# Splitting every second probability tile into rounded halves in a column-softmax attention

### What does this kernel compute?

```python
f = jnp.einsum('bnc,cd->bnd', xf, kernel_f[0, 0])      # 16 wide
g = jnp.einsum('bnc,cd->bnd', xf, kernel_g[0, 0])      # 16 wide
hh = jnp.einsum('bnc,cd->bnd', xf, kernel_h[0, 0])     # 128 wide
s = jnp.einsum('bnd,bmd->bnm', g, f)
beta = jax.nn.softmax(s, axis=1)
v = jnp.einsum('bnm,bmc->bnc', beta, hh)
return gamma * v + x
```

### What was edited?

The even tile of each pair is still an exact f32 product. The odd tile's exponentials are split into a rounded high half (ScalarE) and a rounded low half (GpSimd), and so is its scaled h; `split_product` multiplies them with three rounded matmuls, all into the same bank. ScalarE takes over the scaling of h. Chunk 0 of all pairs is summed in a bank of its own, and the other chunks go through three banks. `tok_b` is also allocated after this stage and not before it.

```diff
@@ -94,6 +94,10 @@
     QUARTER = 1024
     QUARTERS = N // QUARTER
     PAIRS = TILES // GROUP
+    HALVES = 4
+    MOVED = CHUNKS - 1
+    BANKS = 3
+    H_RING = 3
     LOADS = [(0, 1), (1, 2), (2, 4), (4, CHUNKS)]
     with ExitStack() as ctx:
         mem = Memory(nc, ctx, "l0")
@@ -106,7 +110,12 @@
         exps = mem.sb("exps", [P, RING, N])
...
-        h_scaled = mem.sb("h_scaled", [P, RING, C])
+        h_scaled = mem.sb("h_scaled", [P, H_RING, C])
+        h_high = mem.sb("h_high", [P, H_RING, C], F32R)
+        h_low = mem.sb("h_low", [P, H_RING, C], F32R)
+        h_odd = mem.sb("h_odd", [P, C])
+        exps_high = mem.sb("exps_high", [P, HALVES, CHUNK], F32R)
+        exps_low = mem.sb("exps_low", [P, HALVES, CHUNK], F32R)
         quarter_max = mem.sb("quarter_max", [P, RING, QUARTERS])
         neg_max = mem.sb("neg_max", [P, RING])
         total = mem.sb("total", [P, RING])
@@ -134,7 +143,8 @@
         neg_ready = mem.sem("neg_ready")
         exp_ready = mem.sem("exp_ready")
         inverse_ready = mem.sem("inverse_ready")
-        h_scaled_ready = mem.sem("h_scaled_ready")
+        h_scaled_ready, h_odd_ready, h_low_ready = mem.sem("h_scaled_ready"), mem.sem("h_odd_ready"), mem.sem("h_low_ready")
+        exps_high_ready, exps_low_ready = mem.sem("exps_high_ready"), mem.sem("exps_low_ready")
         value_made = mem.sem("value_made")
         value_added = mem.sem("value_added")
         block = ctx.enter_context(nc.Block())
@@ -163,6 +173,13 @@
             sp.wait_ge(stacked, 2)
             early.load(sp)
 
+        def moved(pair, c):
+
+            return pair * MOVED + c - 1
+
+        def sum_bank(pair, c):
+            return value_ps[BANKS if c == 0 else moved(pair, c) % BANKS][:, :]
+
         @block.tensor
         def _(pe):
 
@@ -186,14 +203,19 @@
 
                 pe.wait_ge(h_scaled_ready, GROUP * (pair + 1))
                 for c in range(CHUNKS):
-                    i = pair * CHUNKS + c
-
-                    pe.wait_ge(value_added, i + 1)
-                    for k in range(GROUP):
-                        slot = (GROUP * pair + k) % RING
-                        mm = pe.matmul(value_ps[i % 4][:, :], h_scaled[:, slot, :],
-                                       exps[:, slot, c * CHUNK:(c + 1) * CHUNK], start=(k == 0), stop=(k == GROUP - 1))
-                    mm.then_inc(value_made, 1)
+                    i, s = pair * CHUNKS + c, (pair * CHUNKS + c) % HALVES
+                    if c > 0 and moved(pair, c) >= BANKS:
+
+                        pe.wait_ge(value_added, moved(pair, c) - BANKS + 1)
+                    out, first, last = sum_bank(pair, c), c > 0 or pair == 0, c > 0 or pair == PAIRS - 1
+                    pe.matmul(out, h_scaled[:, pair % H_RING, :], exps[:, GROUP * pair % RING, c * CHUNK:(c + 1) * CHUNK], start=first, stop=False)
+                    if c == 0:
+
+                        pe.wait_ge(h_low_ready, pair + 1)
+
+                    pe.wait_ge(exps_low_ready, i + 1)
+                    split_product(pe, out, (h_high[:, pair % H_RING, :], h_low[:, pair % H_RING, :]), (exps_high[:, s, :], exps_low[:, s, :]),
+                                  False, last).then_inc(value_made, 1)
                     yield
 
             def turn(g):
@@ -209,7 +231,7 @@
 
             def turn_out(g):
 
-                pe.wait_ge(value_added, (PAIRS - 1) * CHUNKS + g + 5)
+                pe.wait_ge(value_added, (PAIRS - 1) * MOVED + g + 1)
 
                 pe.wait_ge(out_step, g + 1)
                 for k in range(4):
@@ -290,23 +312,80 @@
                 if g + 2 < CHUNKS:
                     copy_x(g + 2)
                 round_parts(g)
-            for t in range(TILES):
+            def exponentials(t):
+                if t >= TILES:
+                    return
                 slot = t % RING
-                for g in range(t * QUARTERS, min((t + 1) * QUARTERS, CHUNKS)):
-
-                    act.wait_ge(h_made, g + 1)
-                    act.activation(h_tok[:, 4 * g:4 * g + 4, :].rearrange("p t c -> p (t c)"), value_ps[g % 4][:, :], ACT.Copy).then_inc(h_copied, 1)
 
                 act.wait_ge(neg_ready, t + 1)
                 act.activation(exps[:, slot, :], exps[:, slot, :], ACT.Exp, bias=neg_max[:, slot:slot + 1],
                                accum_out=total[:, slot:slot + 1]).then_inc(exp_ready, 1)
 
+            def high_halves(first, end):
+                for i in range(first, min(end, PAIRS * CHUNKS)):
+                    pair, c = divmod(i, CHUNKS)
+                    t = GROUP * pair + 1
+
+                    act.wait_ge(exp_ready, t + 1)
+                    if i >= HALVES:
+
+                        act.wait_ge(value_made, i - HALVES + 1)
+                    act.activation(exps_high[:, i % HALVES, :], exps[:, t % RING, c * CHUNK:(c + 1) * CHUNK], ACT.Copy).then_inc(exps_high_ready, 1)
+
+            def scale_h(t):
+                if t >= TILES:
+                    return
+                pair, odd = divmod(t, GROUP)
+
+                act.wait_ge(inverse_ready, t + 1)
+                out = (h_high if odd else h_scaled)[:, pair % H_RING, :]
+                act.activation(out, h_tok[:, t, :], ACT.Copy, scale=inverse[:, t % RING:t % RING + 1]).then_inc(h_scaled_ready, 1)
+
+            for t in range(GROUP):
+                for g in range(t * QUARTERS, (t + 1) * QUARTERS):
+
+                    act.wait_ge(h_made, g + 1)
+                    act.activation(h_tok[:, 4 * g:4 * g + 4, :].rearrange("p t c -> p (t c)"), value_ps[g % 4][:, :], ACT.Copy).then_inc(h_copied, 1)
+                exponentials(t)
+
+            act.wait_ge(h_copied, CHUNKS)
+            scale_h(0)
+            high_halves(0, 2)
+            scale_h(1)
+            high_halves(2, HALVES)
+            for pair in range(PAIRS):
+                i, t = CHUNKS * pair + HALVES, GROUP * (pair + 1)
+                exponentials(t)
+                high_halves(i, i + 2)
+                scale_h(t)
+                high_halves(i + 2, i + 4)
+                exponentials(t + 1)
+                high_halves(i + 4, i + 6)
+                scale_h(t + 1)
+                high_halves(i + 6, i + 8)
+
+        @block.gpsimd
+        def _(pool):
+            for pair in range(PAIRS):
+                t, s = GROUP * pair + 1, pair % H_RING
+
+                pool.wait_ge(h_scaled_ready, t + 1)
+                pool.tensor_tensor(h_odd[:, :], h_tok[:, t, :], inverse[:, t % RING:t % RING + 1].to_broadcast([P, C]), ALU.mult).then_inc(h_odd_ready, 1)
+
+                pool.wait_ge(h_odd_ready, pair + 1)
+                pool.tensor_tensor(h_low[:, s, :], h_odd[:, :], h_high[:, s, :].bitcast(F32), ALU.subtract).then_inc(h_low_ready, 1)
+                for c in range(CHUNKS):
+                    i = CHUNKS * pair + c
+
+                    pool.wait_ge(exps_high_ready, i + 1)
+                    pool.tensor_tensor(exps_low[:, i % HALVES, :], exps[:, t % RING, c * CHUNK:(c + 1) * CHUNK],
+                                       exps_high[:, i % HALVES, :].bitcast(F32), ALU.subtract).then_inc(exps_low_ready, 1)
+
         @block.vector
         def _(dve):
 
             dve.sem_inc(out_step, 2)
             dve.sem_inc(score_copied, 2)
-            dve.sem_inc(value_added, 4)
 
             dve.wait_ge(fg_in, 32)
 
@@ -324,27 +403,24 @@
                     dve.tensor_reduce(neg_max[:, slot:slot + 1], quarter_max[:, slot, :], AX.X, ALU.max,
                                       negate=True).then_inc(neg_ready, 1)
 
-            def scale_h(t):
+            def invert_total(t):
                 slot = t % RING
 
                 dve.wait_ge(exp_ready, t + 1)
                 dve.reciprocal(inverse[:, slot:slot + 1], total[:, slot:slot + 1]).then_inc(inverse_ready, 1)
 
-                dve.wait_ge(inverse_ready, t + 1)
-                dve.tensor_scalar(h_scaled[:, slot, :], h_tok[:, t, :], inverse[:, slot:slot + 1], None,
-                                  ALU.mult).then_inc(h_scaled_ready, 1)
-
             def add_chunk(pair, c):
-                i = pair * CHUNKS + c
+                if c == 0 and pair < PAIRS - 1:
+                    return
                 out = value[:, c * CHUNK:(c + 1) * CHUNK]
 
-                dve.wait_ge(value_made, i + 1)
-                if pair == 0:
-                    dve.tensor_copy(out, value_ps[i % 4][:, :]).then_inc(value_added, 1)
+                dve.wait_ge(value_made, pair * CHUNKS + c + 1)
+                if pair == 0 or c == 0:
+                    dve.tensor_copy(out, sum_bank(pair, c)).then_inc(value_added, 1)
                 else:
 
-                    dve.wait_ge(value_added, i - CHUNKS + 5)
-                    dve.tensor_tensor(out, out, value_ps[i % 4][:, :], ALU.add).then_inc(value_added, 1)
+                    dve.wait_ge(value_added, moved(pair - 1, c) + 1)
+                    dve.tensor_tensor(out, out, sum_bank(pair, c), ALU.add).then_inc(value_added, 1)
 
             def stack(g):
 
@@ -369,13 +445,12 @@
```

(10 more changed lines are left out.)

### What did one profiled run look like?

One profiled execution on the slowest core, in us unless ns is written; L12 is line 12 of the kernel. 1 busy time (PEld: TensorE's weight loads), 2 busy tenths in 40 slices (PEclk: granted clock), 3 DMA queues, 4 the chain that ended last, 5 costly groups with the idle time before them and its releaser, 6 DMA issues. The chain is left out here.

```text
span 1073.0 us, 13038 instructions; the slowest of 8 cores (1059.3 to 1073.0 us)
## 1 busy us (share of the span) xinstructions
PE 950.0 (89%) x4868; PEld 615.6 (57%) x4868; DVE 673.0 (63%) x1334; ACT 410.7 (38%) x655; POOL 114.2 (11%) x94
## 2 busy tenths in 40 slices
PE   6889999999997899999947677549989999997997
PEld 3533444344444688888724566538967777763444
DVE  2678888889875854444565675546375135567675
ACT  3434444444443422222245353425422133131684
POOL 0000000000000400000021562304054000000000
PEclk9889999999997999999968898859999999998899
DMA  5000000000000000000062222230000000000000
GB/s 105 1 1 0 1 0 1 0 1 1 0 1 26 1 1 1 1 1 1 1 157 59 71 67 65 64 111 2 1 1 1 1 0 1 1 1 0 11 11 20
DMA packets 39006, 21.10 MB, mean 20 GB/s; under 512 B 3104, under 2 KB 38560, under 8 KB 38944
## 3 DMA queue, kind: packets, MB, share of 16 engines
q1 hardware_dynamic: 38400, 20.01, 7.0%
q10 hardware_dynamic: 544, 0.26, 0.1%
HBM read 15.01 MB, written 5.24 MB: 19 GB/s over the span
## 5 line engine op out<-in xcount | busy, mean ns | idle before, releaser
L301 ACT ACTIVATE l_exps<-l_exps,l_neg_max 128x4096 f32<-128x4096 f32 x32 | 118.8, 3712 | 146.2 <-DVE l_neg_max L324 146.2
L319 DVE TENSOR_SCALAR_CACHE_REDUCE l_exps<-l_score 128x1024 f32<-128x1024 f32 x128 | 151.5, 1219 | 7.1 <-PE l_score L178 7.0
L194 PE MATMUL l_value<-l_exps,l_h_scaled 128*128 128x512 f32 x256 | 121.1, 616 | 3.1 <-issue 3.1
L194 PE MATMUL l_work<-l_exps,l_h_scaled 128*128 128x512 f32 x256 | 118.4, 604 | 0.0
L606 ACT ACTIVATE l_exps<-l_energy 128x512 f32<-128x512 f32 x64 | 38.5, 601 | 121.7 <-PE l_energy L73 121.7
L194 PEld LDWEIGHTS l_value<-l_exps,l_h_scaled 128*128 128x128 f32 x256 | 46.9, 194 | 61.8 <-issue 61.1
L194 PEld LDWEIGHTS l_work<-l_exps,l_h_scaled 128*128 128x128 f32 x256 | 46.0, 189 | 56.6 <-issue 56.6
L683 DVE CAST l_exps_high<-l_exps 128x512 fp32r<-128x512 f32 x64 | 30.1, 471 | 74.2 <-ACT l_exps L606 74.2
L71 PE MATMUL l_work<-l_ahead_conv_high,l_ahead_w_low 128*128 128x512 f32 x144 | 67.0, 466 | 0.0
L73 PE MATMUL l_work<-l_ahead_conv_high,l_ahead_w_high 128*128 128x512 f32 x144 | 57.7, 400 | 0.0
L72 PE MATMUL l_work<-l_ahead_conv_low,l_ahead_w_high 128*128 128x512 f32 x144 | 57.6, 400 | 0.0
(11 more groups left out here) (252 smaller groups left out, 1824.6 us busy)
## 6 DMA issues: line engine op xcount, KB each, us to landing
l2a_v_tile<-l_v SPq DMA_DIRECT2D x128, 49.0 KB
l_y<-whole_tok_b SPq DMA_DIRECT2D x8, 256.0 KB, 3.4
whole_tok_a<-l_y SPq DMA_DIRECT2D x4, 512.0 KB, 7.4
l_v<-l2a_n_tok SPq DMA_DIRECT2D x8, 256.0 KB, 2.8
l2b_w_stage<-in_l_w SPq DMA_DIRECT2D x1, 1152.0 KB, 9.5
whole_tok_a<-in_x SPq DMA_DIRECT2D x2, 512.0 KB, 9.5
out<-whole_tok_b SPq DMA_DIRECT2D x4, 256.0 KB, 2.3
l_l2a_bias<-in_l2a_bias SPq DMA_DIRECT2D x1, 686.0 KB, 4.0
```

The lines of the kernel that those rows point to most:

```text
L194: mm = pe.matmul(value_ps[i % 4][:, :], h_scaled[:, slot, :], exps[:, slot, c * CHUNK:(c + 1) * CHUNK], start=(k == 0), stop=(k == GROUP - 1))
L301: act.activation(exps[:, slot, :], exps[:, slot, :], ACT.Exp, bias=neg_max[:, slot:slot + 1], accum_out=total[:, slot:slot + 1]).then_inc( ...
L319: dve.tensor_scalar(exps[:, slot, q * QUARTER:(q + 1) * QUARTER], score_ps[i % 2][:, :], 1.0, None, ALU.mult, ALU.max, accum_out=quarter_m ...
```

### How long did it take before?

| | |
|---|---|
| median of 2 runs | 1077.66 us (1073.07 to 1082.25) |
| the profiled execution's own time | 1074.61 us |
| its span, slowest core | 1073.0 us (cores 1059.3 to 1073.0) |
| PE busy | 950.0 us, 89% |
| DVE busy | 673.0 us, 63% |
| ACT busy | 410.7 us, 38% |
| POOL busy | 114.2 us, 11% |
| from 100 to 200 us: PE, DVE, ACT, POOL busy | 100.00, 89.59, 43.51, 0.00 us |

### What was predicted before the run?

TensorE was taken to set the pace at 17.14 us a pair; saving 1.4 to 1.7 us less 0.4 to 0.9 given back nets about 1.0 over 16 pairs, 16 us off 1078: 1062 us, range 1050 to 1077.

### Did it help?

The kernel now needs 3.4% more time.

| | before | after |
|---|---|---|
| median | 1078.08 us (10 runs) | 1112.86 us (11 runs) |
| ratio, 95% interval | | 1.0335 (1.0307 to 1.0363) |
| profiled span, slowest core | 1073.0 us | 1110.4 us |
| first stage ends, by core | 332 to 337 us | 361 to 363 us on five cores, 375 to 379 us on three |
| one pair of tiles, steady | 17.14 us | 18.75 us, or 20.38 us where the clock drops |

The change makes the kernel 3.35% slower. Some executions of either kernel were disturbed and lie between 1185 and 1203 us; the ratio leaves them out. The end of the first stage is read from GpSimd's first instruction of the next stage, the length of a pair from the distance between two starts of `h_odd` on GpSimd.

A forecast was written before the change was run, and what follows sets the result against it.

The forecast's parts named there:

- TensorE's own saving: First attention, steady pair: 8 of 16 exact products become three rounded ones each, saving 1.4 us, up to 1.7.
- the better case: Rounded matmul on TensorE nearer 0.21 us than 0.226, so the saving reaches up to 1.7 us a pair.
- The other engines' loads: Per pair: VectorE about 14.0 us, ScalarE about 13, GpSimd 8.5 to 13.5, all below TensorE's new 15.5 us.
- The rival named as the strongest: GpSimd over 2 us a subtraction, 17 to 18 us a pair, kernel about 1085 us; slower by over 2%: 0.11.
- what is given back at each pair's start: Pair's start: from odd reciprocal after chunk 6 to first exps_low, 0.4 to 0.9 us after the covering exact product.
- the link that the prediction did see: Pair's start: GpSimd's first exps_low, after h_odd and h_low, lands 0.4 to 0.9 us after the covering exact product.
- the sum: First attention, per pair: TensorE's saving less what is given back at the start, net 0.6 to 1.3 us.
- the forecast gain: First attention: about 1.0 us a pair over 16 pairs, so 16 us less of 1078.

### Why was the prediction wrong?

Forecast was 1062 us (1050 to 1077) and measured 1112.86 us: slower by 3.35% where 1.5% faster was expected.

**The main cause** is the scaling of h moved to ScalarE, in the place that it got in ScalarE's queue. It waits for VectorE's reciprocal of the even tile, which VectorE does only after it has taken chunk 3's quarters, and the odd tile's exponential stands behind it. TensorE's next pair then waits for what follows that exponential. With h scaled by VectorE again, and all else of the change kept, a pair took 17.08 us and not 18.75, and the kernel 0.9989 of the time before and not 1.0335. With only that reciprocal moved from chunk 4 to chunk 2, or only the scaling moved behind the exponential, it took 1.0094 and 1.0092.

A second link weighs nearly as much: TensorE also waits for GpSimd's first low half of the exponentials. With these low halves left out and the scaling left on ScalarE, a pair took 17.47 us and the kernel 1.0079. This link alone uses up what the rounded products save, and so a kernel with h scaled by VectorE is no faster than the one before; the scaling on ScalarE is what makes it slower.

**TensorE's own saving was put a little too high.** Forecast were 1.4 to 1.7 us of 17.14 a pair. In the steady part, from one set of scores to the next, the changed kernel needs 3.96 us for two chunks and two quarters of scores (its score matmuls start at 214.41 and 218.37 us on core 0), so 15.8 us for a pair's four such stretches, 1.3 us less than 17.14. The rounded matmul was priced at 0.226 us, with 0.21 us as the better case; one starts every 0.23 us.

**The other engines' loads were forecast nearly right.** VectorE was forecast at about 14.0 us a pair, ScalarE at 13, GpSimd at 8.5 to 13.5; measured are 14.1, 12.5 and 10.9. The rival named as the strongest, a GpSimd slowed to over 2 us a subtraction, did not come: a subtraction took 1.28 us.

**The step that failed is what is given back at each pair's start.** The prediction had the chain begin at the odd tile's reciprocal "only after chunk 6" and let it cost 0.4 to 0.9 us, for a first `exps_low` that comes after the exact product covering it. It took for granted that the odd exponential would be done by then. It followed the order of VectorE's queue and not ScalarE's, where the even scaling stands ahead of that exponential, nor did it ask when the exponential's own input, the maximum, is there. So the exact product itself started late: TensorE waited 1.23 us for `h_high` ahead of it and 1.14 us for `exps_low` behind it. Given back were 18.75 - 15.8 = 2.9 us a pair:

- 1.4 us, which the prediction did not have at all, for the scaling and two high halves between the odd maximum and the odd exponential (1.61 us from one to the other; with the early reciprocal 0.19 us);
- 1.3 us for the low halves of the exponentials, the link that the prediction did see and put too low: without them 18.75 became 17.47 us, and with the early reciprocal in both 17.36 became 16.07. Of it 0.86 us came from GpSimd working on h before the first low half of the exponentials;
- 0.2 us that are left with both taken out, 16.07 us.

**A drop of the clock was not in the sum at all.** The two waits at a pair's start are followed, in the first ten pairs of cores 1, 3 and 6, by some 3 us at a granted clock of 0.50, at 1.63 us a time. The slowest core ends the first stage 41 us later than before: 15 x (18.75 - 17.14) = 24 us from the loop and 10 x 1.63 = 16 us from the clock. In each kernel where one of the two links was taken out, the granted clock was 1.00 on every core from 80 to 300 us. Why the drops stop after ten pairs, with waits as long as before, stays open, and no run separated clock and waits.

**What the forecast gain would have needed.** The forecast amounted to 16.1 us a pair. With the even reciprocal ahead of chunk 2, and GpSimd's first low half of the exponentials ahead of its work on h, two reorderings with no work removed, a pair takes 16.50 us and the kernel 0.9900 of the time before (0.9864 to 0.9935).

### What carries over to other kernels?

Moving a small operation to an engine with idle time also puts its wait into that engine's queue, ahead of all that stands behind it there. Before it is moved, write down for each queue what stands behind it, and when the thing that it waits for is due by the other engine's queue. Follow the loop from a stage's start through every engine back to the next start, and add it up beside the engines' loads: here no engine was busy for more than 16.4 us a pair and the loop took 18.75. A long wait in the profile is priced by what it delays, not by its length: ScalarE stood for 5.5 us at the scaling, but the next exponential's own input came late as well, and taking the wait away gave 1.4 us.

### What did the runs show of the hardware that was not expected?

- Two idle stretches of TensorE, 1.23 and 1.14 us, were followed by about 3 us at a granted clock of 0.50, in the first ten pairs of three cores and the first two or three of the other five. Later pairs of the same cores had the same two stretches and kept a clock of 1.00. Where an edit left only one of the two (only the second with the even reciprocal ahead of chunk 2, only the first, up to 1.5 us, without the low halves of the exponentials), the clock stayed at 1.00 from 80 to 300 us on every core.
- TensorE multiplies rounded 128x512 operands every 0.23 us, three of them in 0.69 us, with the weights loaded anew for each; one exact product takes about 0.84 us, an estimate: the 17.14 us pair of the kernel before, less its 16 rounded matmuls, over its 16 exact products.
- GpSimd's subtractions, 1281 ns each, beside a VectorE that was 75% busy left VectorE's pace alone: its quarter took 1219 ns with them and without them.
